# Which edge stage counts which relation: two counting passes beside the eight-head scores, one pass and the experts' weight products beside the one-head scores, and those products loaded pair by pair

## The chip, the cores and the metric

The kernel runs on one core of a Trainium2 chip. The metric is the device time of one launch in microseconds; the comparison is by the median of several runs. Engines are named as the profile names them: PE (TensorE), PEld (its weight loads), DVE (VectorE), ACT (ScalarE), POOL (GpSimd, which here issues the indirect DMAs), SP (SyncE, which here issues all other DMAs).

## What is computed

The reference is a stack of four graph layers and four feed-forward layers over 625 nodes (padded to 640) of width 768, with 20000 edges `src[i] -> dst[i]` (160 tiles of 128 edges) and an edge type in 0..2. Three pieces matter here. The first graph layer runs twice, with eight heads and with one:

```python
fs = (x @ Ws + bs).reshape(-1, H, D)
fd = (x @ Wd + bd).reshape(-1, H, D)
e = jax.nn.leaky_relu(fs[src] + fd[dst], 0.2)
logits = jnp.einsum('ehd,hd->eh', e, attn)
ex = jnp.exp(logits - m[dst])
out = jax.ops.segment_sum((ex / denom[dst])[:, :, None] * fs[src], dst, num_segments=N)
```

The deep experts of the third feed-forward layer end in two products without a nonlinearity between them, so a product of weights, W3 times Wl with a bias row, can be made ahead for each of the 32 experts:

```python
z = jnp.einsum('eng,egb->enb', h, W3) + b3[:, None, :]
out_all = jnp.einsum('enb,ebo->eno', z, Wl) + bl[:, None, :]
```

Later graph layers need, for each pair of nodes, how many edges run between them, in all and for each of the three types.

## The kernel before

`edge_scores` runs once for each of the two graph layers, called from `gat_v2_block`. It walks over the 160 tiles of 128 edges in 20 turns of 8. POOL issues, for each tile, two indirect gathers (`gather`, L691: 128 rows of 776 or 769 floats from each of two tables in DRAM) and one indirect scatter of the scores (`scatter`, L700). The scatter of tile n comes five tiles after its gathers and waits until DVE has scored tile n. It also waits for an earlier scatter: there are G score tables, and a scatter into one waits for the last scatter into the same one. The eight-head stage has one table (G = 1), the one-head stage two (G = 2), so that a scatter there waits for the last but one. DVE adds the two gathered rows (L726), weighs them (L736 or L738), sums by head (L744, eight heads only) and adds the linear part (L750).

Beside this, edges are counted by matrix products of one-hot tiles: ACT makes the one-hot of the target (L794, L797), DVE that of the source (L732), PE multiplies them into PSUM (L819 to L822). One pass over all 160 tiles takes half of the turns, two products for each tile of scores. Pass 0 counts all edges, passes 1 and 2 two of the types; the third type is the difference. At the end of a pass `save_counts` copies PSUM to SBUF and SP stores it. In the eight-head stage of the kernel before, pass 0 fills turns 0 to 9, then the logarithm of the counts is made in turn 10 (`logs`, `logged`, `log_made`), and during the rest PE, ACT and SP make the experts' products: for each of 32 experts SP loads W3 (L879) and Wl (L881), PE multiplies (L857), ACT copies (L810), SP stores to `m.combined` (L885); two experts are under way at a time. In the one-head stage passes 1 and 2 fill all 20 turns.

In both stages `Merger` makes products of the later layers' weights with their attention vectors. SP loads an item at a time in chunks (L399), each after the one ahead has landed and an item after the products of the one ahead; PE's products (L412) are sprinkled between the counting products, from a list `merger.pieces` that is cut by passes. The eight-head stage has 2 items of 6 chunks, the one-head stage 8 items, 4 of them in each of its passes.

`deep_experts_block` works in 16 pairs of experts. SP loads the first weights of a pair (`load_first`, L1831), then the small ones and the gates (`load_small`, four DMAs, L1836 and L1837); PE runs the first product of pair p + 1, then the second product of pair p. Ahead of the loop over pairs SP issues two DMAs that fetch all of `m.combined` into `merged` (L1877). In SP's order the first weights of pair p + 1 stand behind the small loads of pair p, which wait for DVE's gating of pair p - 1 (L1888). When all pairs are done a second block mixes with `merged` (L1982).

In the profile `HT` and `out_rows` are buffers that the edge stages borrow (`log` and `counts2`; `rest`), and `weights_turned` is the merger's buffer, which the experts' Wl borrows too.

## Time and profile before

| | us |
|---|---|
| runs | 4115.6, 4119.21, 4124.55 (median 4119.21) |
| profiled execution, its own time | 4123.63 |
| its span | 4121.9 |
| eight-head edge stage | from 143.8 to 918.6 |
| one-head edge stage | from 1143.8 to 1828.6 |
| deep experts: pairs, then the mixing | 3102 to 3267, to 3384 |

Busy over the whole span: PE 3006.7 us (73%), DVE 1796.0 (44%), ACT 1241.9 (30%), POOL 1252.9 (30%). The stages follow one another, so a share over the span says little: each stage has its own limit. In the rows below, `idle <-X` in brackets is the idle time of the engine just ahead of a row and what ended it; a row of a stretch gives for each engine its busy time and, after x, the instructions that it ran.

### The profile page before, as it was taken

The numbers are of one execution on the slowest core, as the hardware profiler recorded it, in microseconds if no ns is written. First come the engines' busy times: TensorE is split into PE (matmuls) and PEld (weight loads), VectorE is DVE, ScalarE is ACT, GpSimd is POOL, SyncE is SP. The second block draws the span as 40 slices with busy tenths as digits, with TensorE's granted clock in tenths as the row PEclk, the third lists the DMA queues.
The fourth block names the chain that finished last, engine by engine and source line by source line (L and its number), as shares of the span: only waits on it lengthen the run. The fifth ranks groups of instructions, "written<-read, shape, count | busy, mean of one in ns | idle before, by whom it ended". The sixth has DMA issues, their size and how long they took to land. (4 is left out here: it accounts for less than half of the span.)

```text
span 4121.9 us, 41920 instructions
## 1 busy us (share of the span) xinstructions
PE 3006.7 (73%) x12498; PEld 1816.2 (44%) x12498; DVE 1796.0 (44%) x3629; ACT 1241.9 (30%) x1985; POOL 1252.9 (30%) x1118
## 2 busy tenths in 40 slices
PE   4777645107778888764587849789776988879995
PEld 3333212006434444333456425675454555546663
DVE  4587855658356665555357251561321011211111
ACT  0476501006077777741035010550211100000000
POOL 0477755650067777740124000420100000010001
PEclk9999878558889999986789969799887999889998
DMA  7566688752277777753421010111105201135622
GB/s 288 196 188 198 195 277 304 212 164 114 96 234 223 232 213 218 242 183 103 163 74 43 20 64 23 39 43 41 48 7 118 62 26 44 43 139 202 228 101 76
DMA packets 170102, 565.02 MB, mean 137 GB/s; under 512 B 44402, under 2 KB 54002, under 8 KB 166260
## 3 DMA queue, kind: packets, MB, share of 16 engines
q0 software_dynamic: 65840, 275.56, 22.3%
q1 hardware_dynamic: 104132, 287.77, 20.2%
q8 instruction: 77, 1.26, 0.1%
q14 instruction: 53, 0.43, 0.0%
HBM read 564.68 MB, written 69.34 MB: 154 GB/s over the span
## 5 line engine op out<-in xcount | busy, mean ns | idle before, releaser
L819 PE MATMUL psum<-from_hot,to_hot 128*128 128x512 bf16 x2400 | 639.4, 400 | 208.7 <-DVE from_hot L732 188.3
L546 PE MATMUL psum<-weights,HT 128*128 128x384 f32 (+7 forms) x1800 | 567.7, 477 | 29.7 <-DVEq L570 14.5
L726 DVE TENSOR_TENSOR summed<-source_rows,target_rows 128x776 f32<-128x776 f32 (+1 forms) x320 | 308.7, 965 | 467.4 <-DMA target_rows<-to_rows,to_row 465.7
L691 POOL DMA_INDIRECT source_rows<-from_rows,from_row x320 | 344.5, 1077 | 474.8 <-POOLq L507 377.9
L797 ACT ACTIVATE to_hot<-distance,ones 128x640 bf16<-128x640 f16 x480 | 397.4, 828 | 260.7 <-PE psum L822 249.8
L546 PEld LDWEIGHTS psum<-weights,HT 128*128 128x128 f32 x1800 | 337.5, 201 | 258.2 <-issue 70.3
L794 ACT ACTIVATE distance<-iota,minus_to 128x640 f16<-128x640 f16 x480 | 390.0, 813 | 185.1 <-PEq L507 185.1
L819 PEld LDWEIGHTS psum<-from_hot,to_hot 128*128 128x128 bf16 x2400 | 222.1, 103 | 483.3 <-issue 184.0
L700 POOL DMA_INDIRECT grid<-score,cell x320 | 360.6, 1127 | 210.8 <-DMA grid<-score,cell 128.3
L955 POOL TENSOR_SCALAR sum_t<-broad,scores 128x640 f32<-128x640 f32 x95 | 181.4, 1916 | 735.2 <-POOLq L1493 633.9
L691 POOL DMA_INDIRECT target_rows<-to_rows,to_row x320 | 320.2, 1001 | 99.6 <-issue 97.3
L1078 PE MATMUL psum<-ident,probs 128*128 128x128 f32 x825 | 128.9, 298 | 279.2 <-ACT probs L1041 267.8
L1092 PE MATMUL psum<-values,turned_t 128*128 128x192 f32 (+2 forms) x1400 | 290.7, 364 | 19.0 <-PE psum L1078 13.0
L1092 PEld LDWEIGHTS psum<-values,turned_t 128*128 128x128 f32 x1400 | 222.5, 192 | 85.7 <-issue 26.6
L1078 PEld LDWEIGHTS psum<-ident,probs 128*128 128x128 f32 x825 | 101.8, 154 | 301.3 <-ACT probs L1041 284.6
L2284 POOL DMA_INDIRECT tokens<-H,send x10 | 9.8, 983 | 674.1 <-POOLq L2109 671.3
L857 PE MATMUL psum<-weights_turned,counts 128*65 128x384 f32 x256 | 119.7, 627 | 127.3 <-DMA weights_turned<-in_L_ffn_Wl 127.3
L821 PE MATMUL psum<-to_hot,from_hot 128*128 128x512 bf16 x480 | 190.8, 398 | 0.0
L732 DVE TENSOR_SCALAR from_hot<-iota,counted 128x640 bf16<-128x640 f16 x480 | 164.7, 382 | 12.3 <-PE psum L822 11.7
L1041 ACT ACTIVATE probs<-score_t,top 128x640 f32<-128x640 f32 x165 | 135.9, 827 | 112.8 <-DVE top L993 112.8
L320 PE MATMUL psum<-ident,H 128*128 128x128 f32 x270 | 51.9, 369 | 157.4 <-DVE H L282 116.4
L605 DVE COPY values<-psum 128x768 f32<-128x768 f32 (+1 forms) x40 | 39.6, 991 | 279.6 <-PE psum L546 279.4
(366 smaller groups left out, 4081.2 us busy)
## 6 DMA issues: line engine op xcount, KB each, us to landing
gate<-in_L_ffn_w_gate SPq DMA_DIRECT2D x18, 2304.0 KB, 8.7
up<-in_L_ffn_w_up SPq DMA_DIRECT2D x18, 2304.0 KB, 13.7
down<-in_L_ffn_w_down SPq DMA_DIRECT2D x18, 2304.0 KB, 18.7
weights_turned<-in_L_ffn_Wl SPq DMA_DIRECT2D x32, 768.0 KB, 8.3
weights<-in_L_gnn_W SPq DMA_DIRECT2D x8, 2304.0 KB
log_t<-log_counts SPq DMA_DIRECT2D x50, 320.0 KB, 3.3
weights_turned<-in_L_gnn_W_turned SPq DMA_DIRECT2D x36, 384.0 KB
grid<-zeros SPq DMA_DIRECT2D x5, 2560.0 KB, 21.8
```

What stands on the lines that cost most here:

```text
L546: ins = nc.tensor.matmul(m.psum[:, 3 * (u % 2) + c, 0:hi - lo], columns[:, k, t * P:(t + 1) * P], weights[:, j % 2, k, lo:hi], start=(k == ...
L691: nc.gpsimd.indirect_dma_start(out=to[:, j], out_offset=None, in_=table, in_offset=bass.IndirectOffsetOnAxis(ap=row[:, n:n + 1], axis=0)). ...
L700: nc.gpsimd.indirect_dma_start(out=grids[k], out_offset=bass.IndirectOffsetOnAxis(ap=m.cell[:, n:n + 1], axis=0), in_=score[:, n % U], in_ ...
L726: added = steps.mark(nc.vector.tensor_tensor(z, source_rows[:, j], target_rows[:, j], ALU.add))
L732: nc.vector.tensor_scalar(from_hot[:, (H * j + c) % HOTS], m.iota16[:], m.counted[:, passes[n_pass], bass.ds(tile, 1)], None, ALU.is_equal ...
L794: nc.scalar.activation(distance[:, j % 2], m.iota16[:], ACT.Abs, bias=m.minus_to[:, bass.ds(tile, 1)]).then_inc(far.sem, 1)
L797: nc.scalar.activation(to_hot[:, j % HOTS], distance[:, j % 2], ACT.Relu, bias=m.ones[:, 0:1], scale=-1.0).then_inc(to_ready.sem, 1)
L819: nc.tensor.matmul(wide(t), to_hot[:, slot, t * P:(t + 1) * P], from_hot[:, slot, 0:512], start=first, stop=last)
L821: nc.tensor.matmul(m.psum[:, T, :], columns, to_hot[:, slot, 0:512], start=first, stop=last)
L955: ins = nc.gpsimd.tensor_scalar(total[:, u % 2, r], broad[:, r * Hn + h], near[:, t, r * Hn + h:r * Hn + h + 1], None, ALU.add)
L1078: ins = nc.tensor.transpose(m.psum[:, b, (c % 4) * P:(c % 4 + 1) * P], probs[:, u % 2, r, c * P:(c + 1) * P], m.ident[:])
L1092: ins = nc.tensor.matmul(m.psum[:, 4 + 2 * (u % 2) + c, 0:w], turned[:, u % 2, r, k * P:(k + 1) * P], values[r][:, k, h * width + c * w:h ...
```

## The change

The eight-head stage now runs passes 0 and 1 (two counting passes, all 20 turns) and stores the counts of all edges and of type 0. The logarithm is made between the passes as before. The one-head stage runs one pass (type 1) in turns 0 to 9, for which it loads two stored counts first, takes the difference for type 2 at once on DVE, and stores both. Its merger items of the second half are no longer sprinkled between counting products: PE runs them one after the other when the pass is done. Then come the experts' products, with Wl in `HT` instead of the merger's buffer, since that is still in use. In `deep_experts_block` the two large loads of `merged` become one load of 64 rows for each expert: those of the first two pairs ahead of the loop, those of pair p in the loop behind `load_small`.

```diff
@@ -651,8 +651,8 @@
         counts = sb("counts", [P, T, NP], F32)
-        counts2 = m.HT[:, 0:T]
-        rest = spare[:, :, 0:NP]
+        first_type = log = m.HT[:, 0:T]
+        rest = mask = spare[:, :, 0:NP]
@@ -663,13 +663,12 @@
         strip = work[:, 0, 0:NP]
-        log = m.HT[:, 0:T]
         logs, logged, log_made, logs_out = (m.c[k] for k in ("logs_ready", "logs_done", "log_made", "logs_out"))
         experts, HID = 32, 64
         given, kept = (m.c["streamed_a"], m.c["streamed_b"]), (m.c["gate_rows_a"], m.c["gate_rows_b"])
         combined, saved = m.c["mixed"], m.c["mixed_saved"]
         if C == 1:
-            last = merger.buffer[:, 0:4 * D].rearrange("p (s k d) -> p s k d", s=2, k=2)
+            last = m.HT[:].rearrange("p k n -> p (k n)")[:, 0:4 * D].rearrange("p (s k d) -> p s k d", s=2, k=2)
@@ -760,26 +759,29 @@
 
-                for k in range(C):
-                    turns(k * TURNS // H, (k + 1) * TURNS // H, k)
-                    save_counts(k, (counts, counts2)[k])
-                merger.empty_bank(dve)
-                if C == 1:
-                    dve.wait_ge(emptied.sem, emptied.at(1))
+                half = TURNS // 2
+                turns(0, half, 0)
+                save_counts(0, counts)
+                dve.wait_ge(emptied.sem, emptied.at(1))
+                if C == 2:
                     steps.then(nc.vector.tensor_scalar(log[:], counts[:], 1.0, None, ALU.max))
-                    steps.then(nc.vector.tensor_scalar(rest, counts[:], 0.0, MASK, ALU.is_equal, ALU.mult))
+                    steps.then(nc.vector.tensor_scalar(mask, counts[:], 0.0, MASK, ALU.is_equal, ALU.mult))
                     dve.sem_inc(logs.sem, 1)
-                    turns(TURNS // H, TURNS // H + 1)
+                    turns(half, half + 1, 1)
                     dve.wait_ge(logged.sem, logged.at(1))
-                    steps.then(nc.vector.tensor_tensor(log[:], log[:], rest, ALU.add))
+                    steps.then(nc.vector.tensor_tensor(log[:], log[:], mask, ALU.add))
                     dve.sem_inc(log_made.sem, 1)
-                    turns(TURNS // H + 1, TURNS)
-                if C == 2:
-
-                    dve.wait_ge(params.sem, params.at(16))
-                    dve.wait_ge(emptied.sem, emptied.at(2))
-                    steps.then(nc.vector.tensor_tensor(rest, rest, counts[:], ALU.subtract))
-                    nc.vector.tensor_tensor(rest, rest, counts2, ALU.subtract).then_inc(emptied.sem, 1)
+                    turns(half + 1, TURNS, 1)
+                    dve.wait_ge(counts_out.sem, counts_out.at(16))
+                    save_counts(1, counts)
+                    merger.empty_bank(dve)
+                else:
+                    dve.wait_ge(params.sem, params.at(32))
+                    steps.then(nc.vector.tensor_tensor(rest, rest, first_type[:], ALU.subtract))
+                    nc.vector.tensor_tensor(rest, rest, counts[:], ALU.subtract).then_inc(emptied.sem, 1)
+                    turns(half, TURNS - 2)
+                    merger.empty_bank(dve)
+                    turns(TURNS - 2, TURNS)
@@ -797,11 +799,12 @@
 
-                for k in range(C):
-                    turns(k * TURNS // H, (k + 1) * TURNS // H, k)
-                if C == 1:
+                turns(0, TURNS // 2, 0)
+                if C == 2:
                     act.wait_ge(logs.sem, logs.at(1))
                     nc.scalar.activation(log[:], log[:], ACT.Ln, bias=m.zero[:]).then_inc(logged.sem, 1)
+                    turns(TURNS // 2, TURNS, 1)
+                else:
@@ -830,7 +833,7 @@
                     cuts = [1 + (ET // HOTS - 2) * k // parts for k in range(parts + 1)]
-                    pieces = merger.pieces[n_pass * len(merger.pieces) // C:(n_pass + 1) * len(merger.pieces) // C]
+                    pieces = merger.pieces[n_pass * len(merger.pieces) // 2:(n_pass + 1) * len(merger.pieces) // 2]
@@ -847,6 +850,9 @@
                 if C == 1:
+                    for piece in merger.pieces[len(merger.pieces) // 2:]:
+                        if piece is not None:
+                            merger.product(pe, *piece)
@@ -861,16 +867,22 @@
                 rows = lambda k: m.counts[k].rearrange("(t p) s -> p t s", p=P)
+                if C == 1:
+                    sp.dma_start(rest, rows(3)).then_inc(params.sem, 16)
+                    sp.dma_start(first_type, rows(0)).then_inc(params.sem, 16)
+                merger.load(sp)
+                sp.wait_ge(emptied.sem, emptied.at(1))
+                sp.dma_start(rows(saves[0]), counts[:]).then_inc(counts_out.sem, 16)
                 if C == 2:
-                    sp.dma_start(rest, rows(3)).then_inc(params.sem, 16)
-                merger.load(sp)
-                for k, to in enumerate(saves):
-                    sp.wait_ge(emptied.sem, emptied.at(k + 1))
-                    sp.dma_start(rows(to), (counts[:], counts2, rest)[k]).then_inc(counts_out.sem, 16)
-                if C == 1:
                     sp.wait_ge(log_made.sem, log_made.at(1))
                     sp.dma_start(m.logs[3].rearrange("(t p) s -> p t s", p=P), log[:]).then_inc(logs_out.sem, 16)
-                    sp.wait_ge(counts_out.sem, counts_out.at(16))
+                    sp.wait_ge(emptied.sem, emptied.at(2))
+                    sp.dma_start(rows(saves[1]), counts[:]).then_inc(counts_out.sem, 16)
+                    sp.wait_ge(logs_out.sem, logs_out.at(16))
+                else:
+                    sp.wait_ge(emptied.sem, emptied.at(2))
+                    sp.dma_start(rows(saves[1]), rest).then_inc(counts_out.sem, 16)
+                    sp.wait_ge(counts_out.sem, counts_out.at(32))
...
@@ -1197,7 +1208,7 @@
 
-                passes, saves = ((0,), (3,)) if layer == 0 else ((1, 2), (0, 1, 2))
+                passes, saves = ((0, 1), (3, 0)) if layer == 0 else ((2,), (1, 2))
@@ -1836,6 +1847,11 @@
 
+        def load_combined(sp, p):
+            for h in range(2):
+                to = merged[h * HID:(h + 1) * HID, bass.ds(p, 1)].rearrange("r o d -> r (o d)")
+                sp.dma_start(to, m.combined[bass.ds(2 * p + h, 1), 0:HID].rearrange("o r d -> (o r) d")).then_inc(mix_in.sem, 16)
+
@@ -1873,8 +1889,8 @@
                     sp.dma_start(bias[:], m.combined[:, HID]).then_inc(mix_in.sem, 16)
-                    for e in range(2):
-                        sp.dma_start(merged[e * HID:(e + 1) * HID], m.combined.rearrange("(p e) r d -> e r p d", e=2)[e, 0:HID]).then_inc(mix_in.sem, 16)
+                    for p in range(2):
+                        load_combined(sp, p)
@@ -1887,6 +1903,7 @@
                             load_small(sp, p, s)
+                            load_combined(sp, p)
@@ -1961,7 +1978,7 @@
                 steps = Steps(dve, m.c["dve_step"])
-                dve.wait_ge(mix_in.sem, mix_in.at(16 * 5))
+                dve.wait_ge(mix_in.sem, mix_in.at(16 * (3 + E)))
...
```

SP in the eight-head stage (`counts<-counts` stores counts, `log_counts<-HT` the logarithm, `in_L_ffn_W` and `in_L_ffn_Wl` are W3 and Wl), before:

```order
L399 DMA weights_turned<-in_L_gnn_Wod_turned 128x768 x6
L869 DMA counts<-counts 128x5x640
L872 DMA log_counts<-HT 128x5x640
L879 DMA counts<-in_L_ffn_W 128x130
L881 DMA weights_turned<-in_L_ffn_Wl 128x1536
L879 DMA counts<-in_L_ffn_W 128x130
L881 DMA weights_turned<-in_L_ffn_Wl 128x1536
L885 DMA combined<-counts 65x768
L879 DMA counts<-in_L_ffn_W 128x130
L881 DMA weights_turned<-in_L_ffn_Wl 128x1536
```

And after:

```order
L399 DMA weights_turned<-in_L_gnn_Wod_turned 128x768 x6
L875 DMA counts<-counts 128x5x640
L878 DMA log_counts<-HT 128x5x640
L880 DMA counts<-counts 128x5x640
L684 UNCONDITIONAL_BRANCH
```

The 32 experts have left the stage; a second store of counts stands at its end.

SP in the one-head stage, from the merger's last items to the end, before:

```order
L399 DMA weights_turned<-in_L_gnn_W 128x768 x8
L399 DMA weights_turned<-in_L_gnn_W 128x1024 x6
L399 DMA weights_turned<-in_L_gnn_W_turned 128x768 x36
L869 DMA counts<-counts 128x5x640
L869 DMA counts<-HT 128x5x640
L869 DMA counts<-out_rows 128x5x640
L685 UNCONDITIONAL_BRANCH
```

And after:

```order
L399 DMA weights_turned<-in_L_gnn_W 128x768 x8
L399 DMA weights_turned<-in_L_gnn_W 128x1024 x6
L399 DMA weights_turned<-in_L_gnn_W_turned 128x768 x36
L875 DMA counts<-counts 128x5x640
L884 DMA counts<-out_rows 128x5x640
L891 DMA counts<-in_L_ffn_W 128x130
L893 DMA HT<-in_L_ffn_Wl 128x1536
L891 DMA counts<-in_L_ffn_W 128x130
L893 DMA HT<-in_L_ffn_Wl 128x1536
L897 DMA combined<-counts 65x768
L891 DMA counts<-in_L_ffn_W 128x130
L893 DMA HT<-in_L_ffn_Wl 128x1536
```

The experts now stand behind all of the merger's loads and both stores of counts.

SP in the loop over pairs of the deep experts, one pair (`w_46` is first the 128x768 weights, then the 64x64 ones), before:

```order
L1831 DMA w_46<-in_L_ffn_W 128x768
L1885 REGISTER_ALU
L1887 REGISTER_ALU
L1836 ISA
L1836 DMA w_46<-in_L_ffn_W 64x64
L1837 ISA
L1837 DMA gate<-gates 64x640
L1836 ISA
L1836 DMA w_46<-in_L_ffn_W 64x64
L1837 ISA
L1837 DMA gate<-gates 64x640
```

And after, from the last gate of a pair to the first weights of the next:

```order
L1848 DMA gate<-gates 64x640
L1853 ISA
L1853 DMA merged<-combined 64x768
L1853 ISA
L1853 DMA merged<-combined 64x768
L1898 REGISTER_ALU
L1842 ISA
L1842 DMA w_46<-in_L_ffn_W 128x768
```

Two more DMAs stand between the small loads of a pair and the first weights of the next.

## Rows read from the trace of the kernel before

**Rows 1.** Stretches: us, each engine's busy time and instructions, TensorE clock, DMA share, GB/s

```profile
346.00:470.00 124.00, 95.34 (x468) 45.69 (x466) 96.65 (x169) 86.97 (x113) 90.37 (x86) 0.93 0.65 183
546.00:745.00 199.00, 119.66 (x256) 41.93 (x256) 96.50 (x133) 25.25 (x32) 106.56 (x101) 0.80 0.89 299
752.00:890.00 138.00, 0.00 (x0) 0.00 (x0) 98.52 (x135) 0.00 (x0) 99.95 (x101) 0.50 0.68 194
...
1475.00:1500.00 25.00, 19.91 (x89) 8.95 (x88) 18.05 (x39) 16.33 (x22) 19.52 (x19) 0.83 0.85 280
1505.00:1800.00 295.00, 245.61 (x1286) 126.61 (x1285) 178.84 (x429) 223.15 (x289) 230.07 (x214) 0.95 0.74 220
```

**Rows 2.** The scatters' line, 546 to 745: first, last start; waits: us, times

```profile
L700 POOL DMA_INDIRECT grid<-score,cell x34: 988/990/1692, 545.5 to 742.9; - x34
...
  DMA grid<-score,cell: 72.6, 27
```

**Rows 3.** The same line in the one-head stage, 1505 to 1800

```profile
L700 POOL DMA_INDIRECT grid<-score,cell x71: 989/1153/1697, 1507.4 to 1798.0; - x71
...
  DMA grid<-score,cell: 2.4, 8
```

**Rows 4.** Timeline: scatters 50, 70, 80, 159 of eight heads; 80, 159 of one

```profile
384.26 1.00 POOL L700 DMA_INDIRECT grid<-score,cell  x1 [1.01 <-DMA grid<-score,cell]
...
471.40 0.99 POOL L700 DMA_INDIRECT grid<-score,cell  x1 [0.30 <-issue]
...
518.07 1.32 POOL L700 DMA_INDIRECT grid<-score,cell  x1 [0.30 <-issue]
...
907.20 0.96 POOL L700 DMA_INDIRECT grid<-score,cell  x1 [1.88 <-DMA grid<-score,cell]
...
1495.14 0.99 POOL L700 DMA_INDIRECT grid<-score,cell  x1 [0.30 <-issue]
...
1812.48 0.95 POOL L700 DMA_INDIRECT grid<-score,cell  x1 [0.31 <-issue]
```

**Rows 5.** SP: stores of the experts, and the first DMA after each edge stage

```profile
L885 SPq DMA_DIRECT2D combined<-counts x32: 323/328/338, 552.7 to 745.6; - x32
...
918.60 0.35 SPq L941 DMA_DIRECT2D log_t<-log_counts  x1
...
1822.63 0.36 SPq L869 DMA_DIRECT2D counts<-out_rows  x1
...
1828.64 0.34 SPq L941 DMA_DIRECT2D log_t<-log_counts  x1
```

**Rows 6.** DMA queues, 540 to 750: packets, MB, share of the 16 engines

```profile
q1 hardware_dynamic: 11963, 34.29, 48.0%
q0 software_dynamic: 6804, 28.34, 40.5%
```

**Rows 7.** The merger: an item's six loads, first and last start; an item's products

```profile
L399 SPq DMA_DIRECT2D weights_turned<-in_L_gnn_Wod_turned x6: 327/328/328, 312.1 to 334.5; - x6
...
1468.97 4.14 PE L412 MATMUL psum<-vectors_L,weights_turned 128*128 128x8 f32 x36
```

**Rows 8.** Deep experts: landing of the two large loads, then the timeline

```profile
DMA to landing us min/median/max: 18.5/26.0/33.6
...
3146.84 9.69 PE L1898 MATMUL psum<-HT,w 128*128 128x320 f32 x24 [27.11 <-DMA w<-in_L_ffn_W]
...
3182.72 6.73 PE L1898 MATMUL psum<-HT,w 128*128 128x320 f32 x24 [1.25 <-DMA w<-in_L_ffn_W]
...
3192.75 0.48 SPq L1836 DMA_DIRECT2D w<-in_L_ffn_W  x1
3193.43 0.47 SPq L1837 DMA_DIRECT2D gate<-gates  x1
...
3195.82 0.35 SPq L1831 DMA_DIRECT2D w<-in_L_ffn_W  x1
...
3199.11 1.07 PE L1898 MATMUL psum<-HT,w 128*128 128x320 f32 x3 [0.74 <-DMA w<-in_L_ffn_W]
```

More of the change, by code:

```diff
@@ L887, in _ @@
                         sp.wait_ge(slot.sem, slot.at(16 * experts // 2))
-                    sp.wait_ge(logs_out.sem, logs_out.at(16))
-                sp.wait_ge(counts_out.sem, counts_out.at(16 * len(saves)))
+                sp.wait_ge(counts_out.sem, counts_out.at(32))
         for c in landed:
@@ L894, in edge_scores @@
         scored.close(ET), far.close(2 * C * ET)
-        to_ready.close(C * ET), from_ready.close(C * ET), hots_used.close(C * ET), counted.close(C), strip_saved.close(C), strip_turned.close(C), emptied.close(len(saves))
-        counts_out.close(16 * len(saves)), merger.close()
-        if C == 1:
-            logs.close(1), logged.close(1), log_made.close(1), logs_out.close(16), combined.close(experts), saved.close(experts)
+        to_ready.close(C * ET), from_ready.close(C * ET), hots_used.close(C * ET), counted.close(C), strip_saved.close(C), strip_turned.close(C), emptied.close(2)
+        counts_out.close(32), merger.close()
+        if C == 2:
+            logs.close(1), logged.close(1), log_made.close(1), logs_out.close(16)
+        else:
+            params.close(32), combined.close(experts), saved.close(experts)
             for c in given:
@@ L904, in edge_scores @@
             m.c["zeros_out"].close(16 * m.clearing)
-        if C == 2:
-            params.close(16)
 def attend(nc, m, relations, heads, width, values, out, grids=None, broad=None, near=None, logs=()):
@@ L1973, in _ @@
             def _(pe):
-                pe.wait_ge(mix_in.sem, mix_in.at(16 * 5))
+                pe.wait_ge(mix_in.sem, mix_in.at(16 * (3 + E)))
                 for t in range(T):
@@ L1986, in _ @@
                     ins.then_inc(o_ready.sem, 1)
-        mix_in.close(16 * 5), ready.close(1), o_ready.close(T), o_saved.close(T)
+        mix_in.close(16 * (3 + E)), ready.close(1), o_ready.close(T), o_saved.close(T)
 def gcn_block(nc, m, g):
```

## The prediction, on record ahead of the result

> **What bounds the kernel now.** I read the stretches of the two edge stages first, to see which engine each keeps busy, then the waits of the scatters' line, then the timeline at the ends of both stages, and last the pairs of the deep experts.
>
> In both edge stages POOL sets the pace. Its 86 instructions in 124 us of eight-head counting are 4.33 us for a tile (three instructions) [rows 1]; by the scatters it is (471.40 - 384.26) / 20 = 4.36 us [rows 4]. Where nothing is counted and the experts are done it is 138 / (101 / 3) = 4.10 us, with PE and ACT at rest [rows 1]. So counting costs 0.26 us a tile, not the time of its products: DVE is busy 97 of 124 us, PE 95, ACT 87, all inside POOL's 4.36. The one-head stage shows the same with two passes: 295 / (214 / 3) = 4.14 us [rows 1].
>
> What does slow the eight-head stage is the experts' products. From 546 to 745 POOL does 101 instructions in 199 us, and its scatters come every (742.9 - 545.5) / 33 = 5.98 us [rows 1, 2]; POOL sits idle 72.6 us there, waiting for the scatter ahead to land. In the one-head stage that wait is 2.4 us over 71 scatters [rows 3]: with two score tables a scatter waits only for the last but one. A stretch in which the merger loads, at 280 GB/s, shows it best: 19 POOL instructions in 25 us, 3.95 us a tile [rows 1].
>
> In the deep experts PE stands still for 27.11 us, because the third pair's weights are queued behind two loads that take up to 33.6 us to land [rows 8].
>
> **The change, part by part.**
>
> *Eight-head stage.* The first ten turns stay. From scatter 80 at 518.07 to scatter 159 at 907.20 it takes 389.1 us now [rows 4]. Afterwards 75 tiles at 4.36 us are 327 us; the last four come 2.83 us apart as now (0.96 plus 1.88 idle at the last one), 11.3 us; the logarithm's store stalls the scatters by some 3 us. That gives 341.3, and so -48 us. The second save of counts (DVE copies, then a store of 1.6 MB) begins when DVE is done with the last tile, some 10 us ahead of the last scatter. The stage ends 11.4 us after that scatter's issue (907.20 to 918.60) [rows 4, 5], and this covers it; without the cover it would cost 5 us. DVE's stall for save and logarithm exists now too; its 97 us busy in 28.7 tiles, 3.4 us a tile against 4.36, catches up. Bounds: 4.20 us a tile if DVE's load weighs less, -60; 4.8 us if the two passes and the merger's second item disturb each other, -15.
>
> *One-head stage.* Two more loads of counts at the start: +0 to +2. Between the halves DVE makes two subtractions more (3.5 us each); scatters run five tiles, 20 us, behind the gathers, so nothing waits. In the second half counting goes: three instructions of 0.99 us (99.95 / 101 [rows 1]) with 0.30 us between them are 3.9 us a tile in place of 4.15.
>
> The merger's last four items now run in a row. One item is six loads every 4.48 us, 27 us, then products of 4.1 us, some 8 at half the clock [rows 7]. The fifth item's load starts when the fourth's products end, at 1473; four items and the two stores of counts bring SP to the first expert at about 1615. Scatter 80 is at about 1497 by then, so 118 us at 3.9 do 30 tiles, and 49 are left.
>
> In the eight-head stage the experts' stores came every (745.6 - 552.7) / 31 = 6.22 us [rows 5]; with 15 us, an estimate, for the first round trip the 32 took 208 us. How fast do tiles run beside them here? No row shows it. The nearest are 3.95 us (one load at a time, 280 GB/s) and 5.98 us (the same experts, one score table). The DMA engines set the value: 0.89 busy at 299 GB/s [rows 1] is 336 GB/s when always busy. The experts move 32 x 1.05 MB in 208 us, 162 GB/s; 174 GB/s are left for 0.787 MB a tile, 4.5 us. I take that: it lies near the first row, as the wait that made 5.98 is gone. Then 46 of 49 tiles run in the 208 us and 3 more at 3.9, to 1834, less 9 us for the last five, which come without gathers (1495.14 + 79 x 4.15 would be 1823, the row says 1812.48 [rows 4], so these were 2 us apart). With 11.4 us to the end of the stage: 1836.4, against 1828.6 now: +8 us. Now the stage ends with two subtractions and a store that lands 6 us after 1822.63 [rows 5]; these leave. At 3.95 us a tile the experts would end last, at 1826, -3 us. At 5.98 it would be 35 tiles in 208 us and 14 after, +52 us.
>
> *Deep experts.* The third pair's weights will stand behind 0.79 MB in place of 6.3 MB, some 4 us at the rate of the large loads (6.3 MB in 33.6 us), so they land at about 3121.5, PE being ready at 3119.7. It starts there instead of 3146.84: 25.4 us, and 3.0 us because its clock does not fall (9.69 us against 6.73 for 24 products) [rows 8]: -28 us. But the loop is not free. PE waits 0.74 and 1.25 us for first weights in steady state, and two pairs take 3199.11 - 3182.72 = 16.4 us [rows 8]. SP issues these weights only after the small loads of the pair ahead, which wait for DVE; the two new DMAs go in between at 0.68 us each (3192.75 to 3193.43), and 0.39 MB stands ahead in the queue, 0 to 2.7 us, of which I take 0.7. That lengthens two pairs by 2.1 us, 14 pairs by 14 us. Sum: -14 us; bounds -28 (all hidden) and 0 (2.7 us of queue). The mixing waits for all loads now, but the last pair's are issued two pairs ahead of it.
>
> Sum: -48 + 8 - 14 = -54 us. The profiled execution took 4123.6 us, 1.7 above its span and 4.4 above the median; 4123.6 - 54 = 4069.6, on the median's scale 4065.
>
> **The rivals.**
>
> (1) *The experts take equal turns with the gathers.* Where both queues had work they got 40.5% and 48.0% of the engines [rows 6], nearly half each. If that, and not the wait for a scatter, set the pace, gathers get half of 299 GB/s: 5.26 us a tile, 39.5 tiles in 208 us, 9.5 after: 1851 + 11.4, +34 us; total -28, 4091. At the full 5.98 us, +52, total -10, 4109. Against it: 72.6 us of scatter waits [rows 2] are most of the 199 - 34 x 4.1 = 60 us lost, and the one-head stage has none. The Trainium skill (DMA: Bandwidth & Descriptors, Queues, rings and completion order) states that each DMA engine goes round robin over its queues by packets; by that rule this rival would hold. The two shares above agree with it; that both queues were always full they don't show.
>
> (2) *Slower: the experts end last.* Each expert is a round trip of load, product, copy and store with two under way, and it now starts only behind the merger's last load. If faster gathers crowd its loads out, the stage ends at 1615 + 32 P + 3. P is 6.5 us now (208 / 32). The kernel breaks even at +62 us, P = 8.5 us; at 10 us the stage ends at 1938, +109, and the total is +47, 4166. For it: nothing else is then left to hide the experts. Against it: 8.5 us means 123 GB/s for a queue that got 162 and never less than the gathers.
>
> (3) *The loop over pairs eats what the third pair gains*: 0 instead of -14, 4079; inside the range.
>
> (4) *The second pass doesn't fit beside eight heads.* 4.8 us a tile, -15 instead of -48: 4098. Against it: the first half is that very load.
>
> (5) *Better on all sides*: -60, -3, -28: 4028.
>
> **How the numbers follow.** Forecast with rival 3 (4044 to 4085) 0.56; better 0.10; rival 1 at equal turns 0.14, at 5.98 us 0.08; rival 4 0.06; slower 0.06. A measurement of this kernel can tell about 0.2%, 8 us, from no change: faster is below 4111. The 4109 case is split between faster and same. Faster 0.56 + 0.10 + 0.14 + 0.06 + 0.03 = 0.89, same 0.05, slower 0.06. Range: 4035 leaves half of the better cases out, 4107 the slower one and most of the 5.98 case.
>
> **What would show it.** Eight heads: scatter 159 near 860, tiles of 4.3 to 4.4 us in the second half, no long wait between scatters. One head: experts from 1615 (less the 48 us ahead) for 200 to 220 us, tiles of about 4.5 us beside them, the first DMA of the next stage 11 us after the last scatter; if SP's last store comes after that scatter, rival 2 is at work. Deep experts: no idle time of 27 us, two pairs in 18 to 19 us. Scatters at 5 us or more beside the experts, with little wait for a scatter, would be rival 1; with long waits for it, my reading of the two tables falls.

## The result, and the profile after

The changed kernel takes 4107.34 us, the median of 12 runs (4085.98 to 4119.36), against 4123.56 us for the kernel before on the same chip: a ratio of 0.9949, 95% interval 0.9934 to 0.9964. It is faster, by 15 to 27 us where 54 were forecast, and 4107.34 lies just above the range, which ended at 4107. The profiled execution has a span of 4100.6 us, 21.3 less than before.

Three stages carry the difference. An edge stage is counted here from SP's first load of the merger's vectors to SP's first load of the next stage, the deep experts' stage from SP's store of the transposed gates to the load of the next stage's weights. The eight-head stage takes 717.0 us in place of 774.8 (-58), the one-head stage 718.0 in place of 684.5 (+33), and the deep experts' stage 276.1 in place of 284.0 (-8). The rest of the kernel, which the change leaves as it was, took some 11 us more in this pair of profiles; that is taken up under *The sum*.

First the stretches, with the columns of [rows 1]: us, each engine's busy time and instructions, TensorE clock, DMA share, GB/s.

```profile
520.00:820.00 300.00, 213.74 (x1062) 98.23 (x1061) 244.39 (x423) 221.46 (x287) 215.81 (x210) 0.98 0.68 191
1590.00:1770.00 180.00, 97.73 (x204) 33.86 (x205) 85.40 (x177) 20.16 (x25) 135.52 (x125) 0.77 0.93 326
1770.00:1812.00 42.00, 23.79 (x54) 8.73 (x52) 0.00 (x0) 5.64 (x7) 1.92 (x2) 0.80 0.51 161
```

The first is the second half of the eight-head stage, now with its second counting pass: POOL runs 210 instructions in 300 us, 4.29 us a tile, where it took 5.98 beside the experts [rows 1, 2]. In the second the experts run beside the one-head gathers, with the DMA engines 0.93 busy. In the third POOL has only two instructions left, and the stage goes on for 42 us.

The scatters' line beside the experts, 1590 to 1770, to be held against [rows 2, 3], then the timeline of the scatters of [rows 4]: 80 and 159 of eight heads, 80 and 159 of one.

```profile
L699 POOL DMA_INDIRECT grid<-score,cell x44: 957/990/1577, 1591.6 to 1768.8; - x44
...
  DMA grid<-score,cell: 6.0, 3
```

```profile
509.96 0.99 POOL L699 DMA_INDIRECT grid<-score,cell  x1 [0.32 <-issue]
...
848.21 0.96 POOL L699 DMA_INDIRECT grid<-score,cell  x1 [5.14 <-DMA grid<-score,cell]
...
1449.87 1.03 POOL L699 DMA_INDIRECT grid<-score,cell  x1 [0.30 <-issue]
...
1771.62 0.96 POOL L699 DMA_INDIRECT grid<-score,cell  x1 [0.65 <-issue]
```

Beside the experts the scatters are (1768.8 - 1591.6) / 43 = 4.12 us apart, with 6.0 us of waiting in all; over the 40 tiles from 1569.47 to 1738.35, all of them with gathers, it is 4.22 us. The same experts in the eight-head stage made 72.6 us of waits.

The next rows are SP's: the second store of counts, the first load of an expert, the experts' stores, and the first DMA after each edge stage [rows 5]. Beside them stand the DMA queues, 1590 to 1770 [rows 6]: packets, MB, share of the engines.

```profile
859.61 0.34 SPq L952 DMA_DIRECT2D log_t<-log_counts  x1
...
1566.96 0.53 SPq L884 DMA_DIRECT2D counts<-out_rows  x1
1585.21 0.34 SPq L891 DMA_DIRECT2D counts<-in_L_ffn_W  x1
...
L897 SPq DMA_DIRECT2D combined<-counts x32: 343/350/351, 1595.9 to 1809.8; - x32
...
1812.53 0.36 SPq L952 DMA_DIRECT2D log_t<-log_counts  x1
```

```profile
q0 software_dynamic: 8031, 32.61, 53.5%
q1 hardware_dynamic: 8942, 26.05, 39.0%
```

The last expert is stored at 1809.8, 38 us after the last scatter, and 2.7 us later the next stage begins. The stage ends with the experts, one every (1809.8 - 1595.9) / 31 = 6.90 us; the gathers (q0) kept their pace and the experts' queue (q1) got the smaller share. The first load stands at 1585.21 because of what is ahead of it on SP and PE: the merger's last items [rows 7], and behind them the two stores of counts, whose landing SP waits for. PE's rows of three items, then SP's wait (us, times, longest):

```profile
1447.71 15.53 PE L412 MATMUL psum<-vectors_L,weights_turned 128*128 128x8 f32 x72 [18.23 <-DMA weights_turned<-in_L_gnn_W_turned]
1487.37 15.52 PE L412 MATMUL psum<-vectors_L,weights_turned 128*128 128x2 f32 x72 [24.13 <-DMA weights_turned<-in_L_gnn_W_turned]
1528.67 15.52 PE L412 MATMUL psum<-vectors_L,weights_turned 128*128 128x2 f32 x72 [25.78 <-DMA weights_turned<-in_L_gnn_W_turned]
```

```profile
SPq L891 <- DMA counts<-out_rows: 17.7, 1, 17.7
```

Behind the counting pass an item takes 41 us: 24 to 26 us of waiting for its loads, one part after the other into the only buffer, and 15.5 us of products. The fifth item's loads begin at 1422.24 and the last part is on its way at 1566; then SP stands still for 17.7 us until the counts have landed.

Last the deep experts on PE, from the second pair on [rows 8]:

```profile
3107.54 6.62 PE L1915 MATMUL psum<-HT,w 128*128 128x320 f32 x24
...
3118.27 6.72 PE L1915 MATMUL psum<-HT,w 128*128 128x320 f32 x24 [3.03 <-DMA w<-in_L_ffn_W]
...
3136.64 8.41 PE L1915 MATMUL psum<-HT,w 128*128 128x320 f32 x24 [3.03 <-DMA w<-in_L_ffn_W]
...
3157.10 8.41 PE L1915 MATMUL psum<-HT,w 128*128 128x320 f32 x24 [3.44 <-DMA w<-in_L_ffn_W]
```

The 27.11 us of standing still are gone: the third pair's product starts at 3107.54 with no wait. In its place every second pair waits about 3 us, and from the second wait on most of the products behind it take 8.41 us in place of 6.7.

### The profile page after: what moved, and what is told of

It reads as the page before. It is cut to its first block and busy times, and to the rows that moved or that the text cites. A ratio compares the mean times of both kernels' runs of the same rounds, so it can differ in the third digit from the quotient of the medians.

```text
span 4100.6 us, 41977 instructions
## 1 busy us (share of the span) xinstructions
PE 3037.6 (74%) x12498; PEld 1852.7 (45%) x12498; DVE 1797.9 (44%) x3629; ACT 1242.1 (30%) x1985; POOL 1252.2 (31%) x1118
## 5 line engine op out<-in xcount | busy, mean ns | idle before, releaser
L822 PE MATMUL psum<-from_hot,to_hot 128*128 128x512 bf16 x2400 | 620.6, 390 | 256.8 <-DVE from_hot L731 189.7
L690 POOL DMA_INDIRECT source_rows<-from_rows,from_row x320 | 354.2, 1107 | 482.4 <-POOLq L507 385.5
L699 POOL DMA_INDIRECT grid<-score,cell x320 | 350.5, 1095 | 164.0 <-issue 87.5
L412 PE MATMUL psum<-vectors_L,weights_turned 128*128 128x2 f32 (+2 forms) x768 | 123.3, 296 | 109.5 <-DMA weights_turned<-in_L_gnn_W_turned 94.6
L863 PE MATMUL psum<-HT,counts 128*65 128x384 f32 x256 | 121.5, 636 | 101.2 <-DMA HT<-in_L_ffn_Wl 101.2
L412 PEld LDWEIGHTS psum<-vectors_L,weights_turned 128*128 128x128 f32 x768 | 122.0, 253 | 113.5 <-DMA weights_turned<-in_L_gnn_W_turned 95.1
## 6 DMA issues: line engine op xcount, KB each, us to landing
down<-in_L_ffn_w_down SPq DMA_DIRECT2D x18, 2304.0 KB, 18.8
```

What stands on the lines that cost most here:

```text
L412: ins = self.nc.tensor.matmul(self.m.psum[:, self.BANK, first:first + v.n], self.view(v)[:, c, k * P:(k + 1) * P], self.coef[v.key][:, c], ...
L690: nc.gpsimd.indirect_dma_start(out=to[:, j], out_offset=None, in_=table, in_offset=bass.IndirectOffsetOnAxis(ap=row[:, n:n + 1], axis=0)). ...
L699: nc.gpsimd.indirect_dma_start(out=grids[k], out_offset=bass.IndirectOffsetOnAxis(ap=m.cell[:, n:n + 1], axis=0), in_=score[:, n % U], in_ ...
L822: nc.tensor.matmul(wide(t), to_hot[:, slot, t * P:(t + 1) * P], from_hot[:, slot, 0:512], start=first, stop=last)
```

## The experiments

All durations of stages below run between the same marks as above; each is from one profile, while a run's time is the median of its executions. What each run was expected to do was written ahead of it.

**The two parts of the change alone.** First the kernel before with only the pairs, then the changed kernel without them.

```diff
-   for e in range(2):
-       sp.dma_start(merged[...], m.combined[...])     # all 32 at once
+   for p in range(2):
+       load_combined(sp, p)                           # and one in each turn of the loop over pairs
```

> The kernel before with only the pair-by-pair loading of the deep layer's weight products; both edge stages stay as they were. In the changed kernel the 27.1 us wait for all 32 products is gone, but the loop over pairs that follows waits for a product in every second pair and is 19.8 us longer, so that the stage from its first mark to its last is 7.9 us shorter (276.1 for 284.0 us). My theory, that this edit stands by itself, expects about 4115 us here, a stage of 274 to 279 us, 0.2% faster. A rival, that the loop is slow because of something that the edge stages left behind (the clock, the queues), expects the whole 27 us: a stage of about 260 us and 4095 us. A second rival, that the gain is eaten altogether, expects a stage of 284 us and 4123 us.

> The changed kernel with the merged products loaded at once again, so that only the experts' move between the edge stages and the second counting pass are left of the change. My theory expects the eight-head stage 58 us shorter than before (717 us), the one-head stage 33 us longer (718 us), the deep stage as before (284 us), and some 10 us on stages that the change does not touch: 4110 to 4118 us. If the 10 us on the untouched stages are chance and not a consequence of the move, the time is 4098 us. A rival, that the pairs carried nearly all of the gain of 21 us, expects 4123 us.

The pairs alone: 4120.0 us, ratio 0.9989 (0.9972 to 1.0005), deep stage 274.1 us. The edge stages alone: 4117.13 us, ratio 0.9986 (0.9973 to 1.0), stages of 724.7, 714.8 and 283.1 us. So the stages behave alike whatever the other part does, and by the stage the first theory holds: the pairs are worth some 9 us, not 27. The whole times don't show it, since both intervals reach 1.0, and they add up less well: 4.5 and 5.8 us saved, each with an uncertainty of about 6, against 21 for both.

The run with the edge stages alone has the changed kernel's one-head stage once more, and there the experts kept the pace that was forecast. Their stores:

```profile
L897 SPq DMA_DIRECT2D combined<-counts x32: 326/332/333, 1614.5 to 1816.1; - x32
```

They came every (1816.1 - 1614.5) / 31 = 6.50 us, from a first load 499 us after the stage's start, and the last still stood 30 us behind the last scatter (1786.07). The late start is enough to make the experts end last.

**What the experts cost in their new place.** The changed kernel without them (`experts, HID = 0, 64`; the table of their products is filled with zeros ahead).

> The changed kernel without the experts' weight products: the one-head stage only counts, gathers and scatters, and the deep layer reads zeros in place of the products. My theory, that the one-head stage of the changed kernel ends with the experts' round trips, expects the stage to end about 11 us after its last scatter, some 688 us long in place of 718, while the last scatter stands where it stands with the experts (677 us from the stage's start, within 5 us): the gathers do not notice the experts. A rival, in which the experts take DMA from the gathers here as they did in the eight-head stage of before, expects the last scatter 15 us or more earlier, tiles of 3.9 us and less, and a stage of 665 to 673 us.

It takes 4070.71 us, ratio 0.9878 (0.9856 to 0.9901). The last scatter, and the first DMA of the next stage:

```profile
1767.54 0.96 POOL L700 DMA_INDIRECT grid<-score,cell  x1 [0.33 <-issue]
...
1779.02 0.33 SPq L953 DMA_DIRECT2D log_t<-log_counts  x1
```

The stage (680.2 us) now ends 11.5 us after its last scatter, as the eight-head stage does (11.4). That scatter stands 668.7 us from the stage's start; with the experts it stood at 677.1. So the gathers do feel the experts, by 8 us, between what the theory (5) and the rival (15) expected. The other 30 of the 38 us are the experts' own, behind the last scatter. How much the gathers feel is less sure than this pair of profiles makes it: from scatter 80, ahead of the experts, to the last it is 311.4 us without them, and 321.8, 320.8 and 328.5 in the three profiles with them and this code (the changed kernel, the edge stages alone, and the early loads below), so 9 to 17 us more.

**Why the gathers feel them so little here.** One score table in place of two in the one-head stage.

```diff
-   grids = [m.grid] if heads == 8 else m.grid1
+   grids = [m.grid] if heads == 8 else m.grid1[:1]
```

> The changed kernel with one score table in place of two in the one-head stage, so that the scatter of each tile has to wait for the read of the tile before it in the same table, as in the eight-head stage of before. If it is the second table that keeps the gathers from noticing the experts, the tiles beside the experts take 5 to 6 us here in place of 4.1, with waits of the scatters of 1 to 3 us a tile in rows that name the score table, the last scatter comes 50 to 80 us later, and the experts, having more of the queues, take 6.0 to 6.5 us each in place of 6.9; the stage ends with the scatters, at 740 to 770 us. If the two streams share the queues by turns whatever the tables, the tiles stay at 4.1 to 4.4 us and the stage at 718 us.

It takes 4178.68 us, ratio 1.0137 (1.0116 to 1.0159), and a one-head stage of 801.9 us. The scatters' line from 1640 to 1840, the experts' stores, and the queues of that stretch:

```profile
L699 POOL DMA_INDIRECT grid<-score,cell x35: 988/991/1767, 1638.4 to 1835.8; - x35
...
  DMA grid<-score,cell: 59.1, 20
...
L897 SPq DMA_DIRECT2D combined<-counts x32: 344/349/350, 1638.7 to 1842.8; - x32
...
q1 hardware_dynamic: 10945, 31.48, 44.7%
q0 software_dynamic: 6604, 27.07, 41.5%
```

Tiles of (1835.8 - 1638.4) / 34 = 5.81 us with 1.7 us of waiting each, and experts every 6.58 us: the eight-head stage of before has come back, nearly to the queues' shares [rows 2, 6]. With two tables the same experts leave tiles of 4.22 us. So it is the second table that keeps the experts from slowing the gathers. Its loss cost more than expected (the last scatter comes 113 us later, where 50 to 80 were expected), since the scatters wait all along the stage: 40.2 us for a scatter up to the 80th, ahead of any expert, where the changed kernel waits 6.1.

**The late start: all of the merger inside the counting pass.** Its eight products come at the ends of eight parts of the pass, and the experts begin right behind it.

```diff
+   for n in range(len(merger.items)):
+       if ends[n] == part:                  # ends = (2, 5, 7, 9, 11, 13, 15, 17)
+           for k in range(merger.items[n][0].kk):
+               merger.product(pe, n, k)
...
-   for piece in merger.pieces[len(merger.pieces) // 2:]:
-       if piece is not None:
-           merger.product(pe, *piece)
```

> The changed kernel with all eight of the merger's products of the one-head stage inside the counting pass, in place of half of them behind it, so that the experts' products begin right behind the pass. In the changed kernel the first of the experts' weights is issued 491 us after the stage's start, behind the merger's last loads, and the 32 experts at 6.9 us each end the stage 41 us after its last scatter. If that late start is what makes the experts end last, the first load comes some 380 to 420 us after the start here, the experts end 620 to 660 us after it, and the stage ends with its scatters, some 11 us behind the last one, at 682 to 694 us in place of 718: about 4080 us. A rival, that the products of the merger only move, since the counting on TensorE and the loads of the merger's weights in SP's order set the time, expects the first load at 470 us or later and a stage of 710 to 718 us. A second rival, that the experts then slow the gathers, expects the last scatter 20 us or more later than the 677 us of the changed kernel.

It is slower than the changed kernel: 4118.39 us, ratio 0.998 (0.9967 to 0.9994), one-head stage 743.8 us. The experts did what the theory wanted: first load 418 us after the start, last store at 1742.1. But the last scatter came at 1823.86, 732 us from the start. The stretch 1330 to 1490 shows it, then what DVE's line of the count's one-hot rows and POOL's scatters waited for there (1330 to 1500), us and times, and last the scatters' waits for scores over the whole pass (1095 to 1510), with the longest:

```profile
1330.00:1490.00 160.00, 147.89 (x731) 96.86 (x745) 82.01 (x191) 98.11 (x127) 106.44 (x99) 0.81 0.70 208
...
  PE psum L825: 60.5, 8
...
  DVE score L749: 24.9, 4
...
POOL grid L699 <- DVE score L749: 64.0, 9, 17.7
```

PE is full (147.89 of 160 us, at a granted clock of 0.81; the changed kernel's pass has 113.96 of 150 at 0.93, 1290 to 1440). The count's products come late, DVE waits 60.5 us for them with the scores queued behind, and the scatters wait for the scores: (1494.4 - 1329.3) / 34 = 4.86 us from one to the next, where the changed kernel's pass has (1431.0 - 1292.7) / 33 = 4.19. Over the whole pass the scatters wait 64.0 us for scores, where the changed kernel's wait 0.6, and scatter 80 stands 413.8 us from the start in place of 355.3: the whole loss lies ahead of the experts. By its number this is the second rival's case (a last scatter 20 us or more later), by its cause it is none of the expected ones, and it says where the merger must not go.

**The loop over pairs.** The load of a pair's two products directly behind the pair's first weights, ahead of the small loads that wait for DVE.

```diff
    load_first(...)
+   load_combined(sp, p)
    ...                                      # the small loads
-   load_combined(sp, p)
```

> The changed kernel with the deep layer's load of a pair's two weight products issued directly behind the pair's first weights, in place of behind its small parameters, which wait for an earlier step. If the loop over pairs is longer because the products come late in SP's order, the waits of 2.5 to 3.7 us for a product in every second pair go, two pairs take about 16.4 us in place of 18.4 to 20.7, and the stage is 260 to 268 us in place of 276: about 4093 us. If the loop is longer because two more transfers take room on the queue beside the weights, whatever their order, the weights of the pair come later in their turn, and the stage stays at 273 to 278 us.

4086.36 us, ratio 0.9913 (0.9897 to 0.9929), deep stage 262.3 us. The wait ahead of every second pair:

```profile
3117.09 6.72 PE L1915 MATMUL psum<-HT,w 128*128 128x320 f32 x24 [1.90 <-DMA w<-in_L_ffn_W]
...
3134.39 6.72 PE L1915 MATMUL psum<-HT,w 128*128 128x320 f32 x24 [1.97 <-DMA w<-in_L_ffn_W]
...
3152.13 6.72 PE L1915 MATMUL psum<-HT,w 128*128 128x320 f32 x24 [2.40 <-DMA w<-in_L_ffn_W]
```

Two pairs take 17.1 to 18.8 us in place of 18.3 to 20.7, and all but one of the products behind a wait (8.41 us at 3170.09) hold their 6.72 us. So the order on SP made most of the loss. Waits of 1.4 to 2.6 us in most second pairs are left, where before had 0.74 and 1.25 [rows 8]; they may be the room on the queue that the rival named, but no run separates it.

Both edits together:

> The two edits of the two runs before together. If the stages are apart from each other, the gains add up: a one-head stage of 682 to 694 us, a deep stage of 260 to 268 us, and about 4063 us, 1.5% under the kernel before. If the deep stage doesn't move, 4077 us; if the one-head stage doesn't move, 4093 us.

4100.16 us, ratio 0.9939 (0.9923 to 0.9956), with 726.7 and 261.0 us: the early loads repeat their gain; the merger in the pass takes it back.

**What the second counting pass costs with eight heads.** The kernel before without the experts.

> The kernel before without the experts' weight products: its eight-head stage has one counting pass beside the gathers, its one-head stage two, and the deep layer reads zeros. If the whole gain of the eight-head stage is the experts' going, and the second counting pass costs it nothing, the eight-head stage is 715 to 725 us here, as in the four profiles with the two passes and no experts (717.0 to 724.7). If the second pass costs something there, the stage is shorter than 712 us. If the one-head stage gained from giving up its second pass, it is 684 to 690 us here, as before, against 680.2 us in the run without the experts of the changed kernel.

One execution: 4072.18 us, eight-head stage 710.5 us, one-head stage 684.8 us. The ten profiles here that count twice without experts in the eight-head stage take 717.0 to 726.5 us, 722.5 on average. So the experts cost the old stage 64 us (774.8 to 710.5) and the second pass gives 6 to 16 of it back; by this one profile it is not free. The one-head stage (684.8, against 680.2 without the experts in the changed kernel) gains 4.6 by giving it up, which is no more than equal stages scatter (684.5 to 690.0 in three profiles).

**The merger woven among the experts.** The first four of the merger's products stay in the pass; the others follow experts 1, 10, 19 and 28 (counted from 0), and the last three items' loads go out one part at a time behind single experts' loads.

```diff
    ins.then_inc(combined.sem, 1)
+   if e in (1, 10, 19, 28):
+       n = 4 + e // 9
+       for k in range(merger.items[n][0].kk):
+           merger.product(pe, n, k)
...
+   n, c = 5 + (e - 4) // 9, (e - 4) % 9
+   if e >= 4 and n < 8 and c < merger.items[n][0].chunks:
+       merger.chunk(sp, n, c)
```

> The changed kernel with the merger's last four products of the one-head stage placed among the experts' products, in place of ahead of them: the first four stay in the counting pass as they were, the fifth follows the second expert, and the weights of the last three are loaded one part at a time behind the loads of single experts. The counting pass is not lengthened, so that the gathers have no reason to come later; this is what went wrong in the run with all products in the pass. My theory, that the experts end last only since they start late, expects the first expert's load some 365 to 380 us after the stage's start in place of 491, 7 to 8 us an expert, the last of them stored 600 to 640 us after the start, and the stage's end 11 us behind its last scatter: 688 to 700 us in place of 718, and 4070 to 4090 us. A rival, that the transfers of experts, merger and gathers are limited together, expects the last scatter 20 us or more later than the 677 us of the changed kernel, and no gain.

4064.2 us, ratio 0.9853 (0.9829 to 0.9878), one-head stage 687.7 us. SP's first load of an expert, the experts' stores, the last scatter and the next stage's first DMA:

```profile
1464.83 0.35 SPq L895 DMA_DIRECT2D counts<-in_L_ffn_W  x1
...
L904 SPq DMA_DIRECT2D combined<-counts x32: 343/350/351, 1475.2 to 1730.6; - x32
...
1772.43 0.96 POOL L702 DMA_INDIRECT grid<-score,cell  x1 [0.31 <-issue]
...
1783.90 0.36 SPq L959 DMA_DIRECT2D log_t<-log_counts  x1
```

The stage and the time come out a little below the expected ranges. The first load comes 368.6 us after the start in place of 490.7. An expert takes 8.24 us, longer than in any run that is not woven, and it doesn't matter: the last is stored 42 us before the last scatter, which stands at 676.2 us from the start, where it stood in the changed kernel. The 30 us behind the gathers are gone, and the late start is confirmed as their cause.

With the early loads as well:

> The same with the deep layer's products loaded directly behind their pair's first weights, as in the run that gave 4086 us. If the two gains add up, the one-head stage is 688 to 700 us, the deep stage 260 to 264 us, and the time 4055 to 4072 us, 1.3 to 1.6% under the kernel before.

4062.0 us, ratio 0.984 (0.9818 to 0.9861), deep stage 258.6 us, but a one-head stage of 701.2 us. On DVE one row stands out:

```profile
1724.19 0.91 DVE L425 TENSOR_SCALAR merged_L<-psum 128x96 f32<-128x96 f32 x8 [23.27 <-PE psum L415]
```

DVE empties the merger's bank sixteen tiles ahead of its end, and the merger's last product now ends later than that; in the run without the early loads, with the same one-head code, this wait was 7.3 us. So one more edit, the emptying behind the last tile:

```diff
-   turns(half, TURNS - 2)
-   merger.empty_bank(dve)
-   turns(TURNS - 2, TURNS)
+   turns(half, TURNS)
+   merger.empty_bank(dve)
```

> The run with the woven products and the early loads, with one more edit: VectorE copies the merger's results out of PSUM behind its last tile, in place of sixteen tiles ahead of the end. In that run VectorE stood still for 23.3 us at this copy, since the merger's last product, now among the experts, ended only at 1724 us, and the scatters behind it came late: the one-head stage took 701.2 us against 687.7 in the run without the early loads, whose one-head stage is the same code. If this wait is the difference, the stage is 686 to 692 us here, with no wait of VectorE over 10 us, and the time some 10 us less: 4045 to 4058 us. If the difference came from the transfers, the stage stays near 700 us and the time at 4062.

4057.27 us, ratio 0.983 (0.9808 to 0.9852), the fastest kernel here. The emptying comes at 1769.8 with no wait ahead of it; the one-head stage takes 694.5 us, a little over what was expected, the deep stage 257.0. The wait is gone, but the three woven kernels' one-head stages (687.7, 701.2, 694.5) and the last two kernels' intervals don't lie far enough apart to say what it was worth.

## Why the prediction was wrong, step by step

*Eight heads: -48 forecast, right.* Scatter 159 was forecast near 860 and stands at 848.21; from scatter 80 to 159 it is 338.3 us where the sum had 341.3. The -58 of the two profiles is more than the change is worth: the scatters up to the 80th, whose code is as it was, came 7 us earlier in the second profile, and two profiles of the old stage give 772.2 us on average, ten of the new 722.5, so -50. The second pass seems to cost some 12 of the 62 us that the experts' going gives (722.5 against 710.5, one profile); the sum's 4.36 us a tile held counting in.

*One head: +8 forecast, +33 measured; this is where it failed.* The mechanism chosen was the wrong one of two that stood side by side. The tiles beside the experts were taken at 4.5 us, so that the scatters ended last; they were 4.22, halfway to the lower bound of 3.95, and the last scatter came 677 us after the start where the sum had 681. What ended last were the experts, rival 2's mechanism at rival 2's place. Its formula, start + 32 P + 3, was nearly right (714.5 us with the measured numbers, 718.0 measured), and its two numbers were mis-sized. The start is 491 us after the stage's in place of 471, for two reasons. An item was taken as 27 us of loads and some 8 of products, from a row of 36 products at a high clock [rows 7]; that row is half of an item, and these items have 72 products at a granted clock of 0.50, the lower of its two levels, 15.5 us. And of the 142 us forecast from the fifth item's loads to the first expert's, some 10 were left for the two stores of counts (three items of 35 us and a fourth's loads, 27, are 132); SP spent 17.7 waiting for their landing. The other number, P, is 6.90 in place of 6.5 us, beside a share of 39.0% of the DMA engines where the experts had 48.0 [rows 6]. At the forecast's own numbers the experts end 682 us after the start; the later start adds 20 us, the longer P 13, and the formula lacked 3. The start is the surer part: in the three profiles of this code it is 491 to 499 us, while P is 6.90, 6.50 and 6.82. The lower case of the sum (-3) let the experts end last as well, but at 6.5 us and from the early start, so it named the right stream and was still 36 us short. The rival's break-even at P = 8.5 us took the start as given. The error was to work out the experts' end once, at one P, and not beside the scatters' end in each case: the later of the two is the stage's end.

The row shown for the clock at these products is one of the changed kernel, 1443 to 1463:

```profile
1443.00:1463.00 20.00, 15.29 (x72) 15.29 (x72) 11.42 (x23) 0.00 (x0) 15.73 (x15) 0.50 0.70 207
```

*Deep experts: -14 forecast, -8 measured; right in kind, the loop's price mis-sized.* Counted from the first pair's product, the third pair starts 27.7 us earlier, where 25.4 were forecast. From there to the mixing the forecast had 11 us more (14 for the loop, less 3.0 for the clock that doesn't fall), and it is 19.8. Two pairs were forecast at 18.5 us and take 18.3 to 20.7: the wait is as estimated, but behind it most of the products take 8.41 us, for the granted clock is 0.94 over the stretch 3110 to 3190 and not 1.00. This was reckoned for the wait that goes (9.69 against 6.73), and not for the waits that come. Over six profiles with the pairs the stage is 275.2 us on average, over three without 283.7.

*The rivals.* Rival 1, equal turns, fell: beside the experts the gathers keep 53.5% of the engines and 4.22 us a tile. The run with one table, with shares of 44.7 and 41.5%, looks like equal turns, but there POOL stood 59.1 us waiting for a scatter, in which it issued no gather. The Trainium skill (DMA: Bandwidth & Descriptors, Queues, rings and completion order) lets each engine serve in turn the queues that have work; no run here shows both queues with work at all times, so none of them tests the rule. In arguing against rival 1 the prediction called 72.6 us of waits most of some 60 us lost; they are more than all of it, so they showed the cause and not its price. Rival 3, the loop eating all, and rival 4, a second pass that doesn't fit, fell too. Rival 5 fell with the one-head stage, and its 4.20 us a tile with eight heads was 4.29.

*The sum.* Over all profiles the three stages give -50 + 32 - 8 = -26 us, within the 15 to 27 of the timed runs. Stages that the change doesn't touch scatter by as much as its smaller terms: the one behind the eight-head stage took 115.0 to 129.4 us in these kernels, and the later TensorE's granted clock rose from 0.50 to 1.00 there, the longer it was (some 17 us into the stage in the shortest, 52 in the longest). In the first pair of profiles it was 8 us against the change, and 9 in the run with the edge stages alone; later kernels with the same code took 115.0 to 121.6 there, and the kernel before without its experts 129.4, so it is no fixed price of the change. What sets the moment stays open.

## What to carry to other kernels

Where two streams run beside each other, work out the end of both in every case of the sum: the stage ends with the later one, and a stream that is not slowed shifts the bound to its neighbour. Work that must finish in a stage belongs as early in it as its inputs allow, but not on an engine that it fills (the merger in the pass: 743.8 us). The woven order changed no transfer and no product, only when they are issued, and saved 1.0% more than the change itself. A stream that writes by turns into two tables takes a busy neighbour with little loss, the same stream with one table does not (4.22 against 5.81 us a tile); moving a neighbour to the former pays if it then ends before the stream does: the move alone, with the late start, gave 5.8 us with an uncertainty of 6.

## What the runs showed that was not expected

The gathers' pace was nearly the same at a DMA share of 0.71 (without experts: (1739.03 - 1575.7) / 40 = 4.08 us a tile) and of 0.93 (with them: 4.22), and the other queue paid. And a full PE slowed the gathers, which don't use it, by 0.7 us a tile, through the scores that DVE made late. SP also stood still for 17.7 us ahead of the experts' first load, until two stores had landed; no run here moved these stores.
